# Attention output turned by a transfer instead of by matmuls, with the sum before the first layer norm gathered in PSUM

## The chip, the cores and the metric

The kernel runs on one core of one Trainium2 chip. The metric is the device time of one execution in microseconds. A core has five engines that run side by side and meet only at semaphores: TensorE (matmuls, PE in the profile), VectorE (DVE), ScalarE (ACT), GpSimd (POOL) and SyncE (SP), which here issues all transfers. TensorE writes to PSUM, eight banks of 512 float32 columns for each of 128 partitions; GpSimd and the transfers work on the core's other memory alone.

## The reference

The input is `x` of 4 x 1024 tokens with 128 channels, in bfloat16. Cut to what matters:

```
q, k, v = x @ Wq.T + bq, x @ Wk.T + bk, x @ Wv.T + bv      # 16 heads of 64
q, k = rope(q), rope(k)
out = softmax(q @ k.T / 8) @ v                              # per batch and head
x = layernorm(x + out_of_all_heads @ Wo.T + bo)             # (1)
shared = silu(x @ s1.T) * (x @ s2.T) @ s3.T                 # 512 hidden
gates = sigmoid(x @ router.T), the best 2 of 8 (with a bias for the choice) kept
routed = sum over experts of (silu(h1) * h2 * gate) @ w3    # 8 experts of 128
x = layernorm(x + shared + routed)                          # (2)
```

The change concerns line (1): what happens between the attention's output and the normalised `x`.

## The kernel before, in words

The work is written by hand, one stream of instructions for each engine, with semaphores between them. There are three stages.

**Attention.** There are 64 heads (4 batches x 16), walked in order; two neighbouring heads are a pair. A head takes 16 steps `s`. In each step TensorE computes a block of transposed scores (line 446, tile `pE`), of which ScalarE takes the exponential (line 930, `prob`), and a product of it with `v` (line 398, `pO`). In every even step TensorE also computes a row block of plain scores for a later head (line 370, tile `ring`), of which VectorE takes the maximum (line 676). This runs 13 row blocks ahead, so the first row block of head g+2 comes in step 6 of head g, the fourth pair of `ring` matmuls of that head. It reads the operands `qk_aug`, which transfers on SP's queue spread out of `qk_rope` (function `spread`, lines 304 and 306). SP's order within two heads is: `spread` of the first half at an even head, `spread` of the second half, `swap` of `k` (line 298), `maxima` (line 310), then in the odd head `swap` of `q` and `maxima`. GpSimd does the rotation (lines 1010, 1015, 1022) and divides the output of each head by its sum (`scale`, line 1002) into `arena`, where the layout is token in the partition and head and channel along the row.

**Projection, first layer norm, router.** The 4096 tokens are 32 tiles of 128, in eight groups of four. For each tile TensorE turns the eight 128x128 blocks of `arena` over with matmuls against the identity (`b1_tr`, line 506), ScalarE copies them out of PSUM (line 963), TensorE multiplies them by `Wo` and adds a fixed row (`b1_proj`, lines 513 and 515), and VectorE adds `x` (line 743) and takes the statistics (line 736). Once per group VectorE aggregates the statistics (line 724), GpSimd adds epsilon (line 1070) and takes the power -1/2 (line 1072), VectorE forms the shift (line 730) and normalises four tiles (line 753). TensorE turns the normalised tiles over (`x1_tr`, line 535), VectorE casts them to bfloat16 for the router (line 717), ScalarE copies them as float32 for the feed-forward part (line 956), and TensorE computes the router's logits (line 544). The fixed row (lines 521 and 522, copied at 948, subtracted at 710) and the splitting of the router's weights into three bfloat16 parts (lines 759 to 767) are done once. The turned blocks go to `ring`; `projected` names four places in three banks:

```
projected = [pO[:, 0:D], pE[:, 2, 0:D], pE[:, 1, 0:D], pE[:, 2, 0:D]]
```

The order of VectorE in a group is:

```
for u in range(GT):
    dve.tensor_tensor(sum1[:, u, :], projected[u], xtok[...], ALU.add)   # waits for y_full
    b1_stat(G, u - 1)
moments(G + 1)          # aggregate
x1tb_evac(G - 1)        # cast of the group before
shifts(G + 1)           # waits for GpSimd
for u in range(GT):
    dve.tensor_scalar(x1[...], sum1[:, u, :], rstd, shift, ...)
```

**Feed-forward part.** For each of the eight groups TensorE does 12 blocks of up products (line 604) and 12 of down products (line 617); ScalarE takes the silu (line 986), VectorE the product (line 780) and the weighted sums, and the second layer norm runs as the first, with the same lines 1070, 1072 and 730, and the aggregate at line 814. The choice of the experts runs on VectorE beside the first group (lines 843 to 865).

Of the kernel before, what the change touches and what calls it, by code (L numbers as in the profile page):

```python
# [24 lines left out]
ALU = mybir.AluOpType  # L25
# [89 lines left out]
def build(nc, a, out):  # L115

    ctx = ExitStack()
    with ctx:
# [10 lines left out]
        arena = sb("arena", [P, ARENA + NH * DH], BF16)  # L129
        attn_t = arena[:, 0:ARENA].rearrange("p (t c) -> p t c", t=NT)  # L130
# [31 lines left out]
        eps = sb("eps", [P, GT], F32)  # L162
        power = sb("power", [P, GT], F32)
# [18 lines left out]
        sum1 = sb("sum1", [P, GT, D], F32)  # L182
        attn_tr = qk_raw
# [3 lines left out]
        mv = sb("mv", [P, GT, 2], F32)  # L187
        var = sb("var", [P, GT], F32)
        rstd = sb("rstd", [P, GT], F32)
        shift = sb("shift", [P, GT], F32)  # L190
        x1T = sb("x1T", [P, NB * S], F32R)
        x1Tb = qk_cos[:].rearrange("p a s -> p (a s)")
# [15 lines left out]
        projected = [pO[:, 0:D], pE[:, 2, 0:D], pE[:, 1, 0:D], pE[:, 2, 0:D]]  # L208
# [41 lines left out]
        tr_full = sem("tr_full")  # L250
        tr_done = sem("tr_done")
        y_full = sem("y_full")
        sum1_done = sem("sum1_done")
        stat_done = sem("stat_done")
        mv_done = sem("mv_done")
        rstd_done = sem("rstd_done")
        var_done = sem("var_done")
# [26 lines left out]
        def _(sp):  # L284
# [48 lines left out]

            for g in range(NB * NH):
# [32 lines left out]
        def _(pe):  # L367
# [133 lines left out]
            pe.wait_ge(scaled, NH)  # L501
            pe.wait_ge(ld_b, 112)

            def b1_tr(T, r):
                for c in range(PAIRS):
                    mm = pe.matmul(ring[:, r, c * P:c * P + P], attn_t[:, T, c * P:c * P + P], ident[:],
                                   start=True, stop=True, skip_group_check=True)
                mm.then_inc(tr_full, 1)

            def b1_proj(u):  # L510
                o = projected[u]
                for c in range(PAIRS):
                    pe.matmul(o, attn_tr[:, u % 2, c * P:c * P + P], wo[:, c, :],
                              start=(c == 0), stop=False, skip_group_check=True)
                pe.matmul(o, share[:], crow[:], start=False, stop=True, skip_group_check=True).then_inc(y_full, 1)

            def fixed_row():

                pe.wait_ge(bvb_done, 1)
                for c in range(PAIRS):  # L520
                    pe.matmul(pE[:, 0, 0:D], bvb[:, c, :], wo[:, c, :], start=(c == 0), stop=False)
                pe.matmul(pE[:, 0, 0:D], ones[:], bo[:], start=False, stop=True).then_inc(c_full, 1)

            pe.wait_ge(max_done, NB * NH * KT)
            pe.wait_ge(e_done, ENTRIES)
            pe.wait_ge(out_copied, NB * NH * 2)
            b1_tr(0, 0)
            fixed_row()

            def x1_tr(G):  # L530

                if not (G == 0):
                    pe.wait_ge(x1t_r, G)
                for u in range(GT):
                    mm = pe.matmul(pE[:, 0, u * P:u * P + P], x1[:, G * GT + u, :], ident[:],
                                   start=True, stop=True, skip_group_check=True)
                mm.then_inc(x1t_full, 1)

            def router(G):

                pe.wait_ge(x1t_b, G + 1)
                for u in range(GT):
                    for part in range(3):
                        mm = pe.matmul(pO[:, bass.ds(D + (G * GT + u) * NE, NE)],
                                       x1Tb[:, u * P:u * P + P], rw[:, part, :],
# [3 lines left out]
            def b1_group(G, last=False):  # L549
                begin = G == 0  # L550

                pe.wait_ge(scaled, NB * NH if last else ((G + 1) // 2 + 1) * NH)
                for u in range(GT):
                    T = G * GT + u
                    if not (last and u == GT - 1):
                        if not (begin and u == 0):
                            pe.wait_ge(tr_done, T)
                        b1_tr(T + 1, (u + 1) % 2)
                    if u == 3 and not begin:
                        pe.wait_ge(x1_done, G)  # L560
                        x1_tr(G - 1)
                    pe.wait_ge(tr_done, T + 1)
                    if u == 3:
                        pe.wait_ge(sum1_done, T - 1)
                    elif not begin:
                        pe.wait_ge(sum1_done, T - (1 if u == 1 else 3))
                    if begin and u == 0:
                        pe.wait_ge(c_done, 2)
                    b1_proj(u)
                if not (G < 2):  # L570
                    router(G - 2)

            b1_group(0)
            b1_group(1)
            pe.wait_ge(r_split, 5)
            for G in range(2, NG - 1):
                b1_group(G)
            b1_group(NG - 1, True)
            pe.wait_ge(sum1_done, NT)
            router(NG - 2)  # L580
            pe.wait_ge(x1_done, NG)
            x1_tr(NG - 1)
            router(NG - 1)
# [6 lines left out]
            pe.wait_ge(sum1_done, NT)  # L590
# [51 lines left out]
        def _(dve):  # L642
# [9 lines left out]
            dve.memset(eps[:], EPS)  # L652
# [54 lines left out]

            dve.wait_ge(ld_b, 112)
            dve.wait_ge(c_done, 1)
            dve.tensor_tensor(crow[P // 2:, :], pE[P // 2:, 0, 0:D], crow[P // 2:, :], ALU.subtract).then_inc(c_done, 1)  # L710

            def x1tb_evac(G):

                dve.wait_ge(x1t_full, G + 1)
                if not (G == 0):
                    dve.wait_ge(logit_full, G)
                dve.tensor_copy(x1Tb[:, 0:512], pE[:, 0, :]).then_inc(x1t_b, 1)

            def moments(count):

                dve.wait_ge(stat_done, count * GT)
                dve.memset(spacer[:], 0.0)
                for u in range(GT):
                    ins = dve.bn_aggr(mv[:, u, :], stat[:, u, :])
                ins.then_inc(mv_done, 1)

            def shifts(count):

                dve.wait_ge(rstd_done, count)
                dve.scalar_tensor_tensor(shift[:], mv[:, :, 0], -1.0, rstd[:], ALU.mult,  # L730
                                         ALU.mult).then_inc(shift_done, 1)
                dve.wait_ge(shift_done, count)

            def b1_stat(G, u):
                dve.wait_ge(sum1_done, G * GT + u + 1)
                dve.bn_stats(stat[:, u, :], sum1[:, u, :]).then_inc(stat_done, 1)

            def b1_group(G):
                if not (G == 0):
                    dve.wait_ge(x1_done, G)  # L740
                for u in range(GT):
                    dve.wait_ge(y_full, G * GT + u + 1)
                    dve.tensor_tensor(sum1[:, u, :], projected[u], xtok[:, G * GT + u, :],
                                      ALU.add).then_inc(sum1_done, 1)
                    if u:
                        b1_stat(G, u - 1)
                b1_stat(G, GT - 1)
                moments(G + 1)
                if not (G == 0):
                    x1tb_evac(G - 1)  # L750
                shifts(G + 1)
                for u in range(GT):
                    ins = dve.tensor_scalar(x1[:, G * GT + u, :], sum1[:, u, :], rstd[:, u:u + 1],  # L753
                                            shift[:, u:u + 1], ALU.mult, ALU.add)
                ins.then_inc(x1_done, 1)

            b1_group(0)

            dve.tensor_copy(rw[:, 0, :], raw_rw[:]).then_inc(r_split, 1)
            dve.wait_ge(r_split, 1)  # L760
            dve.tensor_tensor(rw_rest[:, 0, :], raw_rw[:], rw[:, 0, :], ALU.subtract).then_inc(r_split, 1)
            dve.wait_ge(r_split, 2)
            dve.tensor_copy(rw[:, 1, :], rw_rest[:, 0, :]).then_inc(r_split, 1)
            dve.wait_ge(r_split, 3)
            dve.tensor_tensor(rw_rest[:, 1, :], rw_rest[:, 0, :], rw[:, 1, :], ALU.subtract).then_inc(r_split, 1)
            dve.wait_ge(r_split, 4)
            dve.tensor_copy(rw[:, 2, :], rw_rest[:, 1, :]).then_inc(r_split, 1)
            for G in range(1, NG):
                b1_group(G)
            x1tb_evac(NG - 1)  # L770
# [11 lines left out]
            def down(G, c, gp, first):  # L782
# [18 lines left out]
                else:  # L801
# [8 lines left out]
                    if u == GT - 1:  # L810
                        dve.wait_ge(ac, n + CHAIN)
                        dve.memset(spacer[:], 0.0)
                        for v in range(GT):
                            ins = dve.bn_aggr(mv[:, v, :], stat[:, v, :])  # L814
                        ins.then_inc(mv_done, 1)

            def finish(G, gp):

# [309 lines left out]
```

## Time and profile before

| | us |
|---|---|
| median of 3 runs | 943.62 (943.08 to 944.17) |
| the profiled execution | 944.93 |
| its span in the trace | 943.1 |

| engine | busy us | share of the span | instructions |
|---|---|---|---|
| TensorE | 889.5 | 94% | 8425 |
| VectorE | 866.8 | 92% | 1423 |
| ScalarE | 735.0 | 78% | 1415 |
| GpSimd | 494.4 | 52% | 352 |

The profiled execution is one of its own, a little above the median. The span reaches from the first to the last instruction; 1.8 us of the execution lie around it. The share of an engine is a mean over stages that have different limits, so the stages have to be read apart. The granted clock is TensorE's, as a share of full speed: 1.0 is 2.4 GHz and 0.5 is 1.2 GHz.

### The profile page before, as it was taken

What the parts mean: (1) busy time and instruction counts of PE and PEld (TensorE: products, weight loads), DVE (VectorE), ACT (ScalarE), POOL (GpSimd) and SP (SyncE); (2) the same over time, 40 slices, a digit from 0 to 9 for tenths busy, and PEclk for the clock granted to TensorE, in tenths of its full rate; (3) what the DMA queues carried; (4) which work ended last, traced back from release to release, by engine and by line L of the source; (5) the groups of instructions that cost most, each with busy time, mean ns of one, the idle gap of its engine ahead of it and who ended that gap; (6) DMA issues with size and microseconds to landing.
All of it is one profiled execution on the core that took longest, in us unless ns stands there. A gap on an engine that the chain in (4) does not pass through costs nothing.

```text
span 943.1 us, 22737 instructions
## 1 busy us (share of the span) xinstructions
PE 889.5 (94%) x8425; PEld 563.6 (60%) x8425; DVE 866.8 (92%) x1423; ACT 735.0 (78%) x1415; POOL 494.4 (52%) x352
## 2 busy tenths in 40 slices
PE   4999999999999999999999999999988799999995
PEld 1355555555555555555555555555557669999995
DVE  6999999999999999999999999999937699999997
ACT  2599999999999999999999999999987643333330
POOL 2787767777676666776766677776052100000001
PEclk8799999999999999999999999999999899999998
DMA  6342222222222222222222222222110000000000
GB/s 168 96 107 71 57 57 48 57 46 47 49 56 57 57 49 56 47 47 46 57 53 57 52 58 47 47 47 46 24 35 2 2 1 13 12 13 12 12 12 23
DMA packets 26752, 43.46 MB, mean 46 GB/s; under 512 B 8466, under 2 KB 12562, under 8 KB 26514
## 3 DMA queue, kind: packets, MB, share of 16 engines
q1 hardware_dynamic: 26642, 42.01, 19.0%
q8 instruction: 67, 1.10, 0.5%
q14 instruction: 43, 0.35, 0.1%
HBM read 6.08 MB, written 2.10 MB: 9 GB/s over the span
## 4 chain that ended last, share of the span: by engine, by line
PE 61%; DVE 19%; ACT 9%; issue 8%; POOL 1%; DMA 1%; POOLq 0%; SPq 0%; DVEq 0%; ACTq 0%
PE pE L446 17%; PE ring L370 15%; DVE nmax L676 11%; PE pO L398 9%; ACT prob L930 8%; PE pE L604 4%; PE ring L604 4%; DVE o_sum L684 3%; PE pO L617 3%; PE pE L617 3%; PE ring L617 3%; PE pE L378 1%; POOL rstd L1072 1%; DVE xT L753 1%; DVE arena L780 1%
## 5 line engine op out<-in xcount | busy, mean ns | idle before, releaser
L676 DVE TENSOR_REDUCE nmax<-ring 128x1 bf16<-128x1024 f32 x512 | 604.7, 1214 | 6.0 <-PE ring L370 5.5
L930 ACT ACTIVATE prob<-pE 128x512 bf16<-128x512 f32 x1024 | 546.3, 613 | 32.5 <-PE pE L446 23.5
L446 PE MATMUL pE<-qk_aug 128*128 128x512 bf16 x1024 | 377.7, 382 | 9.2
L370 PE MATMUL ring<-qk_aug 128*128 128x512 bf16 x1024 | 311.3, 386 | 15.5 <-DMA qk_aug<-qk_rope 6.1
L398 PEld LDWEIGHTS pO<-vt,prob 128*128 128x128 bf16 x4096 | 215.9, 98 | 127.8 <-ACT prob L930 0.6
L398 PE MATMUL pO<-vt,prob 128*128 128x65 bf16 x4096 | 249.7, 193 | 0.4 <-ACT prob L930 0.4
L1022 POOL TENSOR_TENSOR qk_rope<-qk_cos,qk_swap 128x1024 bf16<-128x1024 bf16 x62 | 131.6, 2123 | 149.6 <-DMA qk_aug<-qk_aug 115.9
L1010 POOL TENSOR_TENSOR qk_cos<-qk_raw,cos 128x1024 bf16<-128x1024 bf16 x62 | 131.7, 2123 | 40.6 <-ACT qk_raw L901 28.7
L370 PEld LDWEIGHTS ring<-qk_aug 128*128 128x128 bf16 x1024 | 93.4, 98 | 99.2 <-DVE nmax L676 40.9
L1015 POOL TENSOR_TENSOR qk_swap<-qk_swap,sin 128x1024 bf16<-128x1024 bf16 x62 | 131.6, 2124 | 6.3 <-DMA qk_swap<-qk_raw 6.3
L446 PEld LDWEIGHTS pE<-qk_aug 128*128 128x128 bf16 x1024 | 94.8, 97 | 65.1 <-ACT prob L930 39.4
L1070 POOL TENSOR_TENSOR var<-mv,eps 128x4 f32<-128x4 f32 x16 | 3.2, 201 | 216.5 <-DVE mv L814 182.1
L901 ACT ACTIVATE qk_raw<-pE,bcol 128x512 bf16<-128x512 f32 x120 | 83.3, 694 | 3.6 <-PE pE L378 0.8
L1002 POOL TENSOR_TENSOR arena<-o_sum,recip 128x512 bf16<-128x512 f32 x64 | 66.9, 1045 | 29.6 <-DVE recip L688 29.6
L684 DVE COPY o_sum<-pO 128x260 f32<-128x260 f32 x128 | 54.8, 428 | 29.9 <-PE pO L398 23.7
L986 ACT ACTIVATE prob<-ring 128x512 f32<-128x512 f32 x48 | 28.7, 597 | 55.6 <-PE ring L604 55.6
L986 ACT ACTIVATE prob<-pE 128x512 f32<-128x512 f32 x48 | 28.7, 597 | 55.5 <-PE pE L604 55.5
L378 PE MATMUL pE<-xT,wqkv 128*128 128x512 bf16 x120 | 45.7, 381 | 0.0
L604 PE MATMUL pE<-x1T,w_hi 128*128 128x512 f32 x96 | 43.1, 449 | 0.8 <-DVE arena L780 0.4
L604 PE MATMUL ring<-x1T,w_hi 128*128 128x512 f32 x96 | 42.2, 439 | 0.4 <-DVE arena L780 0.4
L896 ACT ACTIVATE vt<-pE 128x512 bf16<-128x512 f32 x62 | 40.1, 647 | 0.0
L604 PE MATMUL pE<-x1T,w_lo 128*128 128x512 f32 x96 | 38.6, 403 | 0.0
(107 smaller groups left out, 840.8 us busy)
## 6 DMA issues: line engine op xcount, KB each, us to landing
qk_swap<-qk_raw SPq DMA_DIRECT2D x128, 128.0 KB, 2.3
qk_aug<-qk_rope SPq DMA_DIRECT2D x128, 128.0 KB, 2.3
out_dram<-arena SPq DMA_DIRECT2D x8, 256.0 KB, 2.3
raw_w<-in_w_upT SPq DMA_DIRECT2D x4, 384.0 KB, 3.6
qk_aug<-nmax_t SPq DMA_DIRECT2D x64, 2.0 KB
xtok<-in_xtok SPq DMA_DIRECT2D x1, 1024.0 KB
qk_aug<-qk_aug SPq DMA_DIRECT2D x62, 2.0 KB, 1.9
xT<-in_xT SPq DMA_DIRECT2D x1, 768.0 KB, 5.7
```

The lines of the kernel that those rows point to most:

```text
L370: mm = pe.matmul(ring[:, r, half * 512:half * 512 + 512], q_aug[:, par, h, q * P:q * P + P], k_aug[:, par, h, half * 512:half * 512 + 512] ...
L398: mm = pe.matmul(o_view[:, q, :], prob[:, kt, q * P:q * P + P], vt[:, par, kt, h, :], start=(kt == 0 and q == 0), stop=(kt == KT - 1), ski ...
L446: pe.matmul(pE[:, at % SLOTS, :], k_aug[:, par, h, kt * P:kt * P + P], q_aug[:, par, h, qh * HALF:qh * HALF + HALF], start=True, stop=True ...
L604: mm = pe.matmul(H[c % 2][k], (w_hi, w_lo)[part][:, b, :], x1T[:, bass.ts(G, 512)], start=(part == 0), stop=(part == 1))
L617: mm = pe.matmul(o, hid[:, gp, blk, u * P:u * P + P], w3[:, blk, :], start=(part < 2 or b == 0), stop=(part < 2 or b == 3), skip_group_che ...
L676: dve.tensor_reduce(nmax[:, hp, q:q + 1], ring[:, r, :], AX.X, ALU.max, negate=True).then_inc(max_done, 1)
L684: dve.tensor_copy(o_sum[:, hp, 4 * half:4 * half + 4, :], o_view).then_inc(out_copied, 1)
L901: act.activation(qk_raw[:, k, half * 512:half * 512 + 512], pE[:, slot, :], ACT.Identity, bias=bcol[:, k:k + 1]).then_inc(e_done, 1)
L930: act.activation(prob[:, s % PBUF, :], pE[:, at % SLOTS, :], ACT.Exp, scale=SCALE).then_inc(e_done, 1)
L1010: pool.tensor_tensor(qk_cos[:, k, :], qk_raw[:, k, :], cos[:], ALU.mult).then_inc(cos_done[k], 1)
L1015: pool.tensor_tensor(qk_swap[:, k, :], qk_swap[:, k, :], sin[:], ALU.mult).then_inc(sin_done[k], 1)
L1022: pool.tensor_tensor(qk_rope[:, k, :], qk_cos[:, k, :], qk_swap[:, k, :], ALU.add).then_inc(rope_done[k], 1)
```

## The change

Each pair of heads is scaled into a small buffer `stage` of two places, and SP turns it over with one transposing transfer of 128 x 1024 bfloat16 values (256 KB), so `arena` now holds the attention output with the channel in the partition. The transposing matmuls and their copies go. The projection of a group of four tiles fills one PSUM bank, and four banks take turns; `x` is added by a matmul with the identity, and the fixed row is added in the same bank. VectorE takes the statistics from PSUM, adds epsilon itself, and ScalarE normalises out of PSUM. Two PSUM banks and two halves of the cast's target take turns for the turned `x1`. All three engines get a new order of the groups, with the later steps of a group in later turns of the loop. The splitting of the router's weights stands ahead of the stage.

```diff
+        attn_t = arena[:].rearrange("p (c t) -> p c t", c=PAIRS)
+        stage = sb("stage", [P, 2, KT, P], BF16)
-        projected = [pO[:, 0:D], pE[:, 2, 0:D], pE[:, 1, 0:D], pE[:, 2, 0:D]]
+        projected = [ring[:, 0, 0:512], ring[:, 0, 512:1024], ring[:, 1, 0:512], pE[:, 2, :]]
+        flipped = [ring[:, 1, 512:1024], pE[:, 0, :]]
+        row_c = pE[:, 1, 0:D]
...
+            def turn_over(n):
+                at = n // PAIRS * S
+                sp.wait_ge(scaled, 2 * n + 2)
+                sp.dma_start_transpose(attn_t[:, n % PAIRS, at:at + S].rearrange("p (k t) -> p k t", k=KT),
+                                       stage[:, n % 2].rearrange("p k c -> p (k c)")).then_inc(turned[n % 2], 16)
...
                     if kind == "m":
                         sp.wait_ge(e_done, entry(g, turn) + 2)
                         maxima((g + 1) // 2 % 2, (g + 1) % 2)
+                if g % 2 and n:
+                    turn_over(n - 1)
                 if g < 4:
                     load_later(g)
+            turn_over(NB * PAIRS - 1)
...
+            def b1_proj(G):
+                for par in range(2):
+                    pe.wait_ge(turned[par], (G // 2 + 1) * PAIRS // 2 * 16)
+                if G >= len(projected):
+                    pe.wait_ge(x1_done, G - len(projected) + 1)
+                for u in range(GT):
+                    T = G * GT + u
+                    o = projected[G % len(projected)][:, u * D:u * D + D]
+                    for c in range(PAIRS):
+                        pe.matmul(o, attn_t[:, c, T * P:T * P + P], wo[:, c, :],
+                                  start=(c == 0), stop=False, skip_group_check=True)
+                    pe.matmul(o, ident[:], xtok[:, T, :], start=False, stop=False, skip_group_check=True)
+                    if T == 0:
+                        pe.wait_ge(c_done, 2)
+                    mm = pe.matmul(o, share[:], crow[:], start=False, stop=True, skip_group_check=True)
+                mm.then_inc(y_full, 1)
             def x1_tr(G):
+                pe.wait_ge(x1_done, G + 1)
+                if G > 1:
+                    pe.wait_ge(x1t_r, G - 1)
...
+            for G in range(NG + 3):                     # TensorE
+                if G < NG:
+                    b1_proj(G)
+                if 0 <= G - 2 < NG:
+                    x1_tr(G - 2)
+                if G >= 3:
+                    router(G - 3)                       # waits for x1tb_evac(G - 3)
...
+            def variance(count):                        # VectorE
+                dve.wait_ge(mv_done, count)
+                dve.tensor_scalar(var[:, (count - 1) % 2, :], mv[:, (count - 1) % 2, :, 1], EPS, None,
+                                  ALU.add).then_inc(var_done, 1)
...
             def b1_group(G):
+                dve.wait_ge(y_full, G + 1)
                 for u in range(GT):
+                    ins = dve.bn_stats(stat[:, u, :], projected[G % len(projected)][:, u * D:u * D + D])
+                ins.then_inc(stat_done, 1)
                 moments(G + 1)                          # ends with variance(G + 1)
+            for G in range(NG + 3):
+                if G < NG:
+                    b1_group(G)
+                if 1 <= G <= NG:
+                    if G > 2:
+                        dve.wait_ge(x1_done, G - 2)
+                    shifts(G)
+                if G >= 3:
+                    x1tb_evac(G - 3)
...
+            for G in range(NG + 2):                     # ScalarE
+                if G < NG:
+                    act.wait_ge(shift_done, G + 1)
+                    for u in range(GT):
+                        ins = act.activation(x1[:, G * GT + u, :], projected[G % len(projected)][:, u * D:u * D + D],
+                                             ACT.Identity, bias=shift[:, G % 2, u:u + 1], scale=rstd[:, G % 2, u:u + 1])
+                    ins.then_inc(x1_done, 1)
+                if G >= 2:
+                    x1t_evac(G - 2)
...
             def scale(g, hp):                           # GpSimd
                 pool.wait_ge(rec_done, g + 1)
+                if g > 3 and g % 2 == 0:
+                    pool.wait_ge(turned[g // 2 % 2], g // 4 * 16)
+                to = stage[:, g // 2 % 2, :, g % 2 * DH:g % 2 * DH + DH]
...
-                pool.tensor_tensor(var[:], mv[:, :, 1], eps[:], ALU.add).then_inc(var_done, 1)
```

## Rows read from the trace of the kernel before

**Rows 1.** Windows: stretch, its length, busy us of each engine, granted clock, transfers.
```profile
100.00:700.00 600.00, 583.75 (x5919) 327.83 (x5919) 572.27 (x624) 570.58 (x1143) 411.36 (x274) 1.00 0.22 50
700.00:752.00 52.00, 41.93 (x686) 37.18 (x687) 33.81 (x160) 36.71 (x43) 10.75 (x17) 0.93 0.01 2
...
830.00:850.00 20.00, 20.00 (x134) 18.06 (x133) 19.16 (x63) 6.57 (x11) 1.21 (x2) 1.00 0.05 14
```

**Rows 2.** Timeline, one group of the projection stage: start us, duration us, what.
```profile
728.33 0.45 PE L544 MATMUL pO<-rw,qk_cos 128*128 128x8 bf16 x12
...
728.53 0.29 DVE L743 TENSOR_TENSOR sum<-pE,xtok 128x128 f32<-128x128 f32 x1 [0.26 <-PE pE L515]
...
728.73 0.47 DVE L736 BATCH_NORM_STATS2 stat<-sum 128x6 f32<-128x128 f32 x2
...
729.35 0.28 DVE L724 BATCH_NORM_AGGREGATE mv<-stat 128x2 f32<-128x6 f32 x3
...
729.54 0.66 DVE L717 CAST qk_cos<-pE 128x512 bf16<-128x512 f32 x1
...
729.99 1.01 POOL L1072 TENSOR_TENSOR rstd<-var,power 128x4 f32<-128x4 f32 x1
...
731.23 1.12 DVE L753 TENSOR_SCALAR xT<-sum,rstd,shift 128x128 bf16<-128x128 f32 x4
...
733.01 0.61 PE L513 MATMUL pE<-wo,qk_raw 128*128 128x128 bf16 x8 [0.21 <-DVE sum L743]
...
733.51 0.45 PE L544 MATMUL pO<-rw,qk_cos 128*128 128x8 bf16 x12
```

**Rows 3.** Timeline, the end of the stage and the first feed-forward matmul.
```profile
742.77 0.40 PE L535 MATMUL pE<-ident,xT 128*128 128x128 bf16 x4 [0.42 <-DVE xT L753]
...
747.95 0.61 PE L535 MATMUL pE<-ident,xT 128*128 128x128 bf16 x4 [1.59 <-DVE xT L753]
...
750.13 0.76 PE L604 MATMUL pE<-x1T,w_hi 128*128 128x512 f32 x1 [0.30 <-issue]
```

**Rows 4.** Timeline, the start of the stage, and the splits of the router's weights.
```profile
700.49 0.20 DVE L688 RECIPROCAL recip<-o_sum 128x8 f32<-128x8 f32 x1
...
701.85 0.28 ACT L948 ACTIVATE crow<-pE 128x128 bf16<-128x128 f32 x1 [2.21 <-PE pE L522]
...
710.75 0.16 DVE L759 CAST rw<-raw_rw 128x8 bf16<-128x8 f32 x1
...
711.55 0.17 DVE L767 CAST rw<-rw_rest 128x8 bf16<-128x8 f32 x1
```

**Rows 5.** Timeline at an even head's start, and two issue rows (KB each, us to landing).
```profile
409.02 1.19 SPq L304 DMA_DIRECT2D qk_aug<-qk_rope  x2
410.25 0.59 SPq L306 DMA_DIRECT2D qk_aug<-qk_aug  x1
...
415.20 2.13 POOL L1022 TENSOR_TENSOR qk_rope<-qk_cos,qk_swap 128x1024 bf16<-128x1024 bf16 x1 [5.03 <-DMA qk_aug<-qk_aug]
...
416.44 0.59 PE L370 MATMUL ring<-qk_aug 128*128 128x512 bf16 x2
...
qk_aug<-qk_rope SPq DMA_DIRECT2D x128, 128.0 KB, 2.3
...
qk_aug<-qk_aug SPq DMA_DIRECT2D x62, 2.0 KB, 1.9
```

**Rows 6.** Issue rows of 256 KB loads: KB each, us from issue to landing.
```profile
cos<-in_cos SPq DMA_DIRECT2D x1, 256.0 KB, 3.5
...
wqkv<-in_wvT SPq DMA_DIRECT2D x1, 256.0 KB, 4.6
```

**Rows 7.** Windows of TensorE alone: stretch, length, busy us, granted clock, transfers.
```profile
702.00:704.00 2.00, 1.27 (x23) 1.00 0.04 8
...
742.00:744.00 2.00, 1.36 (x25) 1.00 0.00 0
744.00:746.00 2.00, 0.43 (x17) 0.78 0.00 0
```

More of the change, by code:

```diff
@@ L181, in build @@
         raw_w = sb("raw_w", [P, 2 * NBLK, FH], F32)
-        sum1 = sb("sum1", [P, GT, D], F32)
-        attn_tr = qk_raw
         stat = sb("stat", [P, GT, 6], F32)
         spacer = sb("spacer", [P, 1], F32)
[L187 to L190, printed above, removed]
+        mv = sb("mv", [P, 2, GT, 2], F32)
+        power = sb("power", [P, GT], F32)
+        var = sb("var", [P, 2, GT], F32)
+        rstd = sb("rstd", [P, 2, GT], F32)
+        shift = sb("shift", [P, 2, GT], F32)
         x1T = sb("x1T", [P, NB * S], F32R)
-        x1Tb = qk_cos[:].rearrange("p a s -> p (a s)")
+        x1Tb = qk_cos[:, :, 0:512]
         sig, sel, sig1, gate = (
@@ L498, in _ @@
                     pv_mm(1, 1, 1, k)
-            pe.wait_ge(scaled, NH)
             pe.wait_ge(ld_b, 112)
[L504 to L515, printed above, removed]
+            pe.wait_ge(max_done, NB * NH * KT)
+            pe.wait_ge(e_done, ENTRIES)
+            pe.wait_ge(out_copied, NB * NH * 2)
             def fixed_row():
@@ L542, in router @@
                 for u in range(GT):
+                    at = D + (G * GT + u) * NE
                     for part in range(3):
-                        mm = pe.matmul(pO[:, bass.ds(D + (G * GT + u) * NE, NE)],
-                                       x1Tb[:, u * P:u * P + P], rw[:, part, :],
+                        mm = pe.matmul(pO[:, at:at + NE], x1Tb[:, G % 2, u * P:u * P + P], rw[:, part, :],
                                        start=(part == 0), stop=(part == 2), skip_group_check=True)
                 mm.then_inc(logit_full, 1)
[L549 to L574, printed above, removed]
-            pe.wait_ge(r_split, 5)
[L576 to L583, printed above, removed]
+            fixed_row()
+            pe.wait_ge(r_split, 5)
+            for G in range(NG + 3):
[5 more added lines that the diff above has]
+                    router(G - 3)
             pe.wait_ge(w_split, 2)
@@ L727, in shifts @@
             def shifts(count):
+                k = (count - 1) % 2
                 dve.wait_ge(rstd_done, count)
-                dve.scalar_tensor_tensor(shift[:], mv[:, :, 0], -1.0, rstd[:], ALU.mult,
+                dve.scalar_tensor_tensor(shift[:, k, :], mv[:, k, :, 0], -1.0, rstd[:, k, :], ALU.mult,
                                          ALU.mult).then_inc(shift_done, 1)
[L732 to L736, printed above, removed]
@@ L738, in b1_group @@
             def b1_group(G):
-                if not (G == 0):
-                    dve.wait_ge(x1_done, G)
+                dve.wait_ge(y_full, G + 1)
                 for u in range(GT):
[L742 to L747, printed above, removed]
@@ L748, in b1_group @@
-                moments(G + 1)
[L749 to L769, printed above, removed]
@@ L1065, in _ @@
                 scale(g, g % 2)
-            for G in range(0, 2 * NG):
-                pool.wait_ge(mv_done, G + 1)
-                pool.tensor_tensor(var[:], mv[:, :, 1], eps[:], ALU.add).then_inc(var_done, 1)
+            for G in range(2 * NG):
                 pool.wait_ge(var_done, G + 1)
-                pool.tensor_tensor(rstd[:], var[:], power[:], ALU.pow).then_inc(rstd_done, 1)
+                if G > 1:
+                    pool.wait_ge(shift_done, G - 1)
+                    pool.wait_ge(x1_done, min(G - 1, NG))
+                    if G - 2 >= NG:
+                        pool.wait_ge(out_ready, G - 1 - NG)
+                pool.tensor_tensor(rstd[:, G % 2, :], var[:, G % 2, :], power[:], ALU.pow).then_inc(rstd_done, 1)
 _IN = ["xT", "xtok", "wqT", "wkT", "wvT", "bqT", "bkT", "bvT", "bo", "woT", "w_upT", "w_downT", "rwT",
```

83 lines of the change are left out of this document (32 added, 51 removed).

## The prediction

> **What bounds the kernel now.** I read the windows by stage first. From 100 to 700 us VectorE and TensorE are busy 95 and 97% of the time and the matrix clock is full: the attention, some 660 us that the change does not mean to touch. In the projection stage, 700 to 752 us, no engine is full: TensorE 42 of 52, VectorE 34, ScalarE 37. From 830 us the feed-forward part has TensorE at 20.0 of 20 and VectorE at 19.2 [rows 1]. So the projection stage is bound by hand-offs, and the timeline shows which. From the router matmuls of one group to those of the next it is 5.18 us (728.33 to 733.51), eight times over. The chain is VectorE sum, statistics, aggregate, GpSimd var and rstd (1.01 us, idle time for VectorE but for one cast of 0.66), four normalising operations (1.12 us), and only then the next sums, which hold up the next projection [rows 2]. At the end another chain without overlap follows: transpose, cast, copy, and the first feed-forward matmul at 750.13 [rows 3]. That start is the number to move; what follows it is rigid.
>
> **The stage, part by part.** Gone are 256 TensorE transposes of the attention output (eight a tile) and their 32 ScalarE copies, the 32 additions of x and the 32 normalising operations on VectorE, and GpSimd's eight var operations. New on TensorE are 32 matmuls with the identity that add x. A group is then 4 x 10 matmuls of 128 columns. Eight take 0.45 us from the first start to the next instruction (733.01, with the share matmul, to the router at 733.51 is nine in 0.50) [rows 2], 0.056 each, so 40 take 2.25 us; the four transposes of x1 take 0.22 and the router's twelve 0.30. TensorE needs 2.8 us a group, against 5.18 now. If nothing else bound it, eight groups would take 22 us.
>
> But something does. The new order on TensorE is projection of G, transposes of G-2, router of G-3. The router of G-3 waits for VectorE's cast of G-3, and VectorE does this cast only after the statistics of G, which wait for the projection of G. So the projection of G, the work of VectorE and the router of G-3 stand end to end, and the projection of G+1 is queued behind that router. One turn of the loop, in rows: four bn_stats 0.2 apart, the last 0.28 long: 0.88; aggregate with its hand-off 0.42; the variance addition, a small operation like the router's splits that stand 0.2 apart [rows 4]: 0.10 to 0.20 before the next can start; shift 0.12 to 0.2; cast 0.66; together 2.2 us. Then 0.14 to TensorE, router 0.30, projection 2.25, and 0.19 from the last matmul's start to VectorE (hand-offs of the size of the 0.15 between 729.20 and 729.35): 5.1 us. The steady period hardly changes from 5.18.
>
> The gain is at the ends, because four banks let the first groups go without that wait. Start: the last reciprocal is at 700.49; the five splits of the router's weights, now ahead of the stage, take 1.0 us (they stand at 710.75 to 711.7 now), so TensorE can begin at 701.8. The fixed row, its copy of 0.28 and the subtraction fit beside that [rows 4]. Projection 0 ends at 704.2, 1 at 706.5, 2 at 708.7. The transposes of group 0 wait for its x1: end of projection 1, plus 1.55 to its shift, 0.16, and four ScalarE operations of 128 columns, for which I take the 0.28 of the copy of crow [rows 4], so 1.1 us: 709.4. Projection 3 ends at 712.0. From there four periods of 5.1: projection 7 ends at 732.3. End: shift of group 7 behind GpSimd's 1.01 us at 734.9; ScalarE then has a copy, four normalisations and another copy in a row, to 737.3, which hold up the transposes of group 7 (its bank); 0.45 for these, cast 0.7, copy 0.6: 739.2. The first feed-forward matmul then comes at 739.5 and not at 750.1: **-10.6 us**.
>
> **The matrix clock.** Today it stays full through the stage because TensorE is busy 80 to 90% of it. It falls to 0.50 between 744 and 746, where TensorE had been busy 0.43 of 2 us after 1.36 in the two before; between 702 and 704 it was busy 1.27 of 2 and the clock held [rows 7]. In the new loop TensorE rests about 2.3 us in every 5.1. So I expect the clock to fall in some of groups 4 to 7. Four transposes of 128 columns take 0.40 us at the full clock and 0.61 at the half [rows 3], 0.053 more each, so a cold group of 40 costs 2.1 us more. None cold: 0; all four cold: +8.4. The rows lie on both sides and I take half: **+4.2**. The feed-forward part starts cold either way, as today.
>
> **The feed-forward part.** Each of its eight groups gets VectorE's variance operation in place of GpSimd's var. The last chain is as long as before (0.20 on GpSimd against 0.16 to 0.2 on VectorE). Inside, about 0.25 us more per group meets 0.84 us of idle VectorE in 20 [rows 1]: 0 if hidden, 2.0 if nothing is. I take **+0.5**.
>
> **The attention.** Here the change adds a transfer of 256 KB, inside the core's memory, for each of 32 pairs, on SP's queue. From the fourth head on it stands behind the maxima of an odd head, ahead of the spreads of the next even head. Its own wait, for the two heads' scaling, is met long before (the head that it waits for ended one and a half heads earlier). GpSimd's new wait, for the pair two before, has over a head of margin. The slot on SP matters. The spread of the first half starts at 409.02, its third transfer at 410.25, which lands 1.9 us later, at 412.2. The first matmul that needs it is the ring pair that starts at 416.44, the fourth of its head [rows 5]. So the slack is about **4.1 us**; all 29 later places have the same order. What the transposing transfer takes of it no row shows. From below: the 0.6 us of a plain issue. From above: eight issues, one for each block of 128 columns, of 0.6 to 0.7 us, so 5.6, if it is drawn up block by block. The nearest rows by size are the 256 KB loads, which land after 3.5 and 4.6 us [rows 6] where 128 KB take 2.3 [rows 5]. The second spread and the swap after it have more room, and GpSimd, which waits for the second spread, idles 5.0 us there today, so it has that much room before its own work is late [rows 5]. I take 1.2 to 2.5 us: hidden, **0**. If the 5.6 were true, 1.5 us x 29 = 44 us would come on top. The last pair's transfer is issued at 702 and is wanted by projection 6, after 720: nothing.
>
> The Trainium skill, "VectorE: DVE Perf Modes", The three transpose paths, gives the transposing transfer of one 128x128 block 1309 ns, and 390 ns for TensorE's. By that, eight blocks in sequence would hold the rings 10.5 us and the delay past the slack would be 6.4 us a pair, an estimate of +185 us. "Advanced Engine Details and Errata", X-Bar Transpose (TRN2), says on the other hand that these transfers are as fast as plain ones; by that nothing is late. No row here decides between them.
>
> **Sum.** -10.6 + 4.2 + 0.5 = -5.9 on the span of 943.1, so 937.2. Around the span the profiled execution had 1.8 us more (944.93), which gives 939.0. That execution stood 1.3 above the median of 943.62, so in terms of the median: 937.7.
>
> **Rivals.**
> (a) The clock holds. Same chain without the 4.2: 933.5. For it: 1.27 busy of 2 at full clock from 702 to 704 [rows 7]. Against: the fall at 745. Bounds 932 to 934.
> (b) All of groups 4 to 7 run cold: 942, still faster, by under 2 us.
> (c) The loop is shorter than I trace it: the cast gets done before the next statistics and TensorE's 2.8 us become the period, eight groups in 22 us. The stage would end near 731: about 926. Against: the written order on VectorE.
> (d) Slower. The transposing transfer delays the first spread of each even head by more than its 4.1 us of slack, and TensorE then stands at the fourth ring pair, VectorE behind it, 29 times. The stage's gain is used up at 5.9 / 29 = 0.2 us a pair, so it decides from a delay of 4.3 us. At 5.6 it is 944 + 38 = about 980. If the rings take 10 us, over 1100. For it: no such transfer is in the trace, SP's issues are 0.6 us even for simple ones, and SP is the queue on which the spreads sit. Against: 4.1 us is seven plain issues.
>
> **Chances.** Forecast with a part of the groups cold 0.45 (935 to 941), (a) 0.17, (b) 0.10, (c) 0.05, (d) 0.23, of which 0.07 below 952. Forecast 937.7; the range 930 to 952 leaves out (c) and most of (d), about 0.2. Within 0.2% (1.9 us, what a measurement of this kernel can tell) lies a part of (b) and of (d): 0.08. Slower 0.20, faster 0.72.
>
> **What would show it.** Right: the spacing of the router groups stays near 5.1 us while the first three projections are 2.3 apart; the cast ends before each router; the first feed-forward matmul comes near 740 to 744; granted clock below 1 in windows between 714 and 735; SP's transposing rows shorter than 4 us and no wait of the ring matmuls for a DMA between 100 and 690 us, where the period of a pair stays 21.1 us. Wrong: that wait appears, or the attention ends later than 700.3; or the router spacing is near 3; or it is above 6 at full clock.

## The result and the profile after

| | before | after |
|---|---|---|
| median of 5 runs, us | 943.65 (943.08 to 944.18) | 939.19 (938.12 to 939.99) |
| span of the profiled execution, us | 943.1 | 936.4 |
| last reciprocal of the attention, us from the start | 700.49 | 699.80 |
| first feed-forward matmul, us from the start | 750.13 | 742.80 |

The ratio is 0.9946, 95% interval 0.9935 to 0.9957: faster by 0.54%. The forecast was 937.7. The span shrank by 6.7 us: 6.6 in the projection stage (from the last reciprocal to the first feed-forward matmul: 49.64 us before, 43.00 after), 0.7 in the attention, and the feed-forward part took 0.6 more (192.97 to 193.60). The medians differ by 4.5 us only: the profiled execution before (944.93) stood 1.3 above its median, the one after (938.28) 0.9 below. The 0.7 of the attention cannot be put down to the change: in the traces of e1, e2, e3 and e6 to e10 below it ends anywhere from 699.61 to 701.62.

The windows of the kernel after; columns as in [rows 1].
```profile
100.00:693.00 593.00, 577.39 (x5848) 324.16 (x5846) 570.95 (x622) 563.49 (x1131) 406.71 (x273) 1.00 0.30 62
...
702.00:712.00 10.00, 9.03 (x162) 8.86 (x160) 4.49 (x32) 3.01 (x8) 3.04 (x3) 1.00 0.38 107
712.00:722.00 10.00, 5.89 (x104) 5.55 (x102) 4.21 (x24) 3.98 (x10) 2.01 (x2) 0.93 0.01 2
722.00:732.00 10.00, 6.03 (x95) 5.59 (x94) 4.28 (x24) 3.93 (x10) 2.01 (x2) 0.84 0.01 2
732.00:742.00 10.00, 5.41 (x82) 5.03 (x81) 4.32 (x16) 4.46 (x13) 1.01 (x1) 0.67 0.00 0
```
TensorE is busy for 9.0 of the first ten microseconds of the stage, when four banks are free, and then 54 to 60% of the time. The attention is as it was. The granted clock, which before was 1.00 up to 744 us, sinks from stretch to stretch.

One turn of the new loop, from the timeline; it answers to [rows 2].
```profile
714.40 0.46 PE L555 MATMUL pO<-rw,qk_cos 128*128 128x8 bf16 x12 [2.05 <-DVE qk_cos L712]
714.71 0.61 PE L531 MATMUL ring<-wo,arena 128*128 128x128 bf16 x8
...
716.94 0.39 PE L545 MATMUL ring<-ident,xT 128*128 128x128 bf16 x4
717.14 0.89 DVE L739 BATCH_NORM_STATS2 stat<-ring 128x6 f32<-128x128 f32 x4 [2.80 <-PE ring L536]
...
718.17 0.28 DVE L719 BATCH_NORM_AGGREGATE mv<-stat 128x2 f32<-128x6 f32 x3
718.49 0.17 DVE L726 TENSOR_SCALAR var<-mv 128x4 f32<-128x4 f32 x1
718.57 0.16 DVE L733 SCALAR_TENSOR_TENSOR shift<-mv,rstd 128x4 f32<-128x4 f32 x1
718.65 0.68 DVE L712 CAST qk_cos<-pE 128x512 bf16<-128x512 f32 x1
...
718.76 1.50 ACT L942 ACTIVATE xT<-pE,shift,rstd 128x128 bf16<-128x128 f32 x4 [3.00 <-DVE shift L733]
719.39 0.46 PE L555 MATMUL pO<-rw,qk_cos 128*128 128x8 bf16 x12 [2.06 <-DVE qk_cos L712]
```
Read it as a ring: the router (714.40) frees TensorE for the projection, whose end lets VectorE start its statistics (717.14); variance, shift and cast follow without a gap; the cast ends at 719.33 and the next router comes at 719.39. TensorE idles 2.06 us, VectorE 2.80 us, each waiting for the other. The period is 4.99 us against 5.18 before.

The later routers of the same timeline, and a projection (eight matmuls a row) that runs at half the clock:
```profile
720.26 0.78 PE L531 MATMUL ring<-wo,arena 128*128 128x128 bf16 x8
...
721.04 1.06 PE L531 MATMUL ring<-wo,arena 128*128 128x128 bf16 x8
...
725.69 0.46 PE L555 MATMUL pO<-rw,qk_cos 128*128 128x8 bf16 x12 [1.89 <-DVE qk_cos L712]
...
730.71 0.47 PE L555 MATMUL pO<-rw,qk_cos 128*128 128x8 bf16 x12 [2.09 <-DVE qk_cos L712]
...
737.24 0.46 PE L555 MATMUL pO<-rw,qk_cos 128*128 128x8 bf16 x12 [2.09 <-DVE qk_cos L712]
```
The spacings are 4.99, 6.30, 5.02 and 6.53. The two long ones hold the rows of 1.06 us for eight matmuls that take 0.61 at the full clock.

The transposing transfer on SP's queue, at the same place as [rows 5] (the fourth row is the second spread, 2.62 us after the first):
```profile
408.24 1.26 SPq L336 DMA_TRANSPOSE arena<-stage  x1
409.61 1.94 SPq L302 DMA_DIRECT2D qk_aug<-qk_rope  x2
411.59 0.59 SPq L304 DMA_DIRECT2D qk_aug<-qk_aug  x1
412.23 1.22 SPq L302 DMA_DIRECT2D qk_aug<-qk_rope  x2
```
and its own summary, issue in ns and landing in us (least, median, greatest):
```profile
L336 SPq DMA_TRANSPOSE arena<-stage x32: 1231/1266/1481, 72.2 to 701.2; - x32
...
DMA to landing us min/median/max: 3.0/3.1/5.0
```
It holds SP for 1.27 us and lands after 3.1. The swap of `q` stands at 404.05 and 425.13: the pair takes 21.08 us, as before (404.77 and 425.84, 21.07). No matmul of the scores waits for a transfer between 100 and 690 us.

### The profile page after: what moved, and what is told of

The parts are those of the page before. It is cut to its first block, busy times and chain, and to the rows that moved or that the text cites. A ratio compares the mean times of both kernels' runs of the same rounds, so it can differ in the third digit from the quotient of the medians.

```text
span 936.4 us, 22240 instructions
## 1 busy us (share of the span) xinstructions
PE 872.4 (93%) x8201; PEld 553.4 (59%) x8201; DVE 852.5 (91%) x1374; ACT 715.8 (76%) x1415; POOL 490.9 (52%) x336
## 3 DMA queue, kind: packets, MB, share of 16 engines
q8 instruction: 65, 1.06, 0.5%
## 4 chain that ended last, share of the span: by engine, by line
PE 46%; issue 27%; DVE 16%; ACT 9%; DMA 1%; SPq 0%; POOL 0%; POOLq 0%; DVEq 0%; ACTq 0%
PE pE L454 17%; PE ring L378 16%; DVE nmax L658 11%; PE pO L406 9%; ACT prob L914 8%; DVE o_sum L666 3%; PE pE L386 1%; PE ring L531 1%; DVE stat L739 1%; PE pE L531 1%; PE pE L392 0%; DMA qk_aug<-qk_aug 0%; DMA xT<-in_xT 0%; PE pE L401 0%; ACT xT L942 0%
## 5 line engine op out<-in xcount | busy, mean ns | idle before, releaser
L378 PE MATMUL ring<-qk_aug 128*128 128x512 bf16 x1024 | 306.4, 381 | 19.7 <-DMA qk_aug<-qk_rope 6.2
L1052 POOL TENSOR_TENSOR rstd<-var,power 128x4 f32<-128x4 f32 x16 | 16.1, 1008 | 214.6 <-DVE var L726 192.0
L977 POOL TENSOR_TENSOR stage<-o_sum,recip 128x512 bf16<-128x512 f32 x64 | 66.8, 1044 | 29.1 <-DVE recip L670 29.1
L761 DVE TENSOR_TENSOR arena<-prob,pE 128x512 f32<-128x512 f32 x48 | 32.8, 683 | 6.9 <-ACT prob L960 5.5
```

What stands on the lines that cost most here:

```text
L378: mm = pe.matmul(ring[:, r, half * 512:half * 512 + 512], q_aug[:, par, h, q * P:q * P + P], k_aug[:, par, h, half * 512:half * 512 + 512] ...
L977: pool.tensor_tensor(to, o_sum[:, hp, :, 0:DH], recip[:, hp, :].unsqueeze(2).to_broadcast([P, KT, DH]), ALU.mult).then_inc(scaled, 1)
```

## The experiments

The plain copy (e7) leaves out the turning; all others compute what the changed kernel computes. The ratios are to the kernel before, run on the same chip.

**The cast first (e1).** Undoes the order that I took to be the bound.
```diff
+                if G >= 3:
+                    x1tb_evac(G - 3)
                 if G < NG:
                     b1_group(G)
                 ...
                     shifts(G)
-                if G >= 3:
-                    x1tb_evac(G - 3)
```


> VectorE does the cast of group G-3 ahead of the statistics of group G; nothing else is changed. My theory (the written order puts projection G, VectorE's work and router G-3 end to end): the router no longer waits for the statistics, the spacing of the routers falls from 5.0 us (6.3 and 6.5 where the clock is half) to about 3.0, bound by the loop projection, statistics, shift, ScalarE's four, transposes over two groups; the clock stays full in the loop; five periods at 2.0 us less and 2.8 us of cold time gone: 926 to 929. Rival (the statistics, GpSimd and ScalarE chain binds the loop, the cast's place does not matter): spacing stays above 4.5 and the time above 935.

Measured: 929.88 us, ratio 0.9847 (0.9825 to 0.9868). The theory holds. Two lines of VectorE's order are worth more than the whole change: 9.3 us against 4.5. The routers, from its timeline:
```profile
714.00 0.45 PE L555 MATMUL pO<-rw,qk_cos 128*128 128x8 bf16 x12
717.96 0.45 PE L555 MATMUL pO<-rw,qk_cos 128*128 128x8 bf16 x12
720.72 0.45 PE L555 MATMUL pO<-rw,qk_cos 128*128 128x8 bf16 x12
724.68 0.45 PE L555 MATMUL pO<-rw,qk_cos 128*128 128x8 bf16 x12
```
None waits for the cast. The spacings alternate between 2.76 (TensorE's own work, as worked out) and 3.96, a mean of 3.36 and not 3.0, and the time came out 1 us above the range given (on another chip, e10 below, the same kernel took 928.81). The longer one has a second wait that I had not counted:
```profile
724.46 0.38 PE L545 MATMUL ring<-ident,xT 128*128 128x128 bf16 x4 [1.04 <-ACT x1T L936]
```

**Filling the rest of the loop (e2).** Takes away the idle time and leaves everything else.
```diff
+                if 3 <= G < NG:
+                    for _ in range(34):
+                        pe.matmul(pE[:, 1, D:2 * D], ident[:], ident[:], start=True, stop=True, ...)
                 if G >= 3:
                     router(G - 3)
```


> TensorE gets 34 matmuls of 128 columns on the identity, into a free place that nobody reads, between the transposes and the router of turns 3 to 7 of the loop, where it now waits about 2.2 us. Theory (the two router spacings of 6.3 and 6.5 are half-clock time from the rest in the loop, and cost 2.8 us): the granted clock is 1.0 to the end of projection 7, all spacings are 5.0 to 5.1, the time is 936 to 937. Rival (the long spacings have another cause, or the clock falls anyway): 939 or more.

Measured: 937.60 us, ratio 0.9926 (0.9904 to 0.9948). The routers, from its timeline:
```profile
716.88 0.46 PE L556 MATMUL pO<-rw,qk_cos 128*128 128x8 bf16 x12 [0.16 <-DVE qk_cos L717]
721.87 0.46 PE L556 MATMUL pO<-rw,qk_cos 128*128 128x8 bf16 x12 [0.16 <-DVE qk_cos L717]
726.89 0.46 PE L556 MATMUL pO<-rw,qk_cos 128*128 128x8 bf16 x12 [0.19 <-DVE qk_cos L717]
731.91 0.46 PE L556 MATMUL pO<-rw,qk_cos 128*128 128x8 bf16 x12 [0.19 <-DVE qk_cos L717]
736.93 0.46 PE L556 MATMUL pO<-rw,qk_cos 128*128 128x8 bf16 x12 [0.19 <-DVE qk_cos L717]
```
All spacings are 4.99 to 5.02: four take 20.05 us where they took 22.84, so the half clock cost the loop of that execution 2.8 us. The traces show that; the whole times do not by themselves, since the intervals of the two ratios overlap, and the time is 0.6 us above the range that the theory gave. Its profiled execution started the stage colder (granted clock 0.86 from 700 to 712, where the changed kernel had 1.00) and lost 1.6 us there.

**Two banks (e3).**
```diff
-        projected = [ring[:, 0, 0:512], ring[:, 0, 512:1024], ring[:, 1, 0:512], pE[:, 2, :]]
+        projected = [ring[:, 0, 0:512], ring[:, 0, 512:1024]]
```


> The list of projection banks is cut from four to two; the rest of the change stands. Theory (the gain is at the ends, from the four banks that let the first groups run ahead): projections 2 and 3 now wait for ScalarE's normalisation of groups 0 and 1, each about 3.2 us after the projection before, and the steady period grows by 0.3 to 0.5: 5 to 8 us more, 944 to 947, that is no better than the kernel before. Rival (the gain is the removed transposes and copies as such, the bank count is incidental): within 1 us of 939.

Measured: 953.30 us, ratio 1.0100 (1.0077 to 1.0123). The direction is the theory's, 14 us over the changed kernel and not 5 to 8. Two rows of its timeline:
```profile
733.01 1.01 PE L531 MATMUL ring<-wo,arena 128*128 128x128 bf16 x8 [0.57 <-ACT xT L942]
...
736.16 0.61 PE L531 MATMUL ring<-wo,arena 128*128 128x128 bf16 x8
```
Ahead of the projection TensorE now idles 0.57 us until ScalarE's normalisation has freed the bank, as expected; but most of each projection runs at half the clock (granted 0.72 to 0.78 from 712 to 754), and the period is 6.9 to 7.3 us. I had left the clock out of that expectation. Of the 15.7 us that the stage of this trace is longer than in the changed kernel, 10.0 lie before the first router: the two waits of the fill, 3.3 and 2.9 us, which are the expected 6.2, and half clock in projections 0, 2 and 3. The other 5.6 are in the four turns of the loop. With two banks the change would have been a loss.

**Three and four transposing transfers a pair (e5, e4).** These grow the cost that I had put at nothing until it shows.
```diff
+                if n:
+                    sp.wait_ge(turned[(n - 1) % 2], ((n - 1) // 2 + 1) * 16 * TIMES)
                 sp.dma_start_transpose(attn_t[...], stage[:, n % 2]...).then_inc(turned[n % 2], 16)
+                for i, k in enumerate(EXTRA):       # [8, 8] or [8, 8, 7] blocks
+                    sp.dma_start_transpose(spare[:, 8 * i:8 * i + k],
+                                           stage[:, n % 2, 0:k]...).then_inc(turned[n % 2], 16)
```


> The same with three transposing transfers a pair. Theory: a delay of 4.1 to 4.9 us, at the edge of the slack: 0 to 0.8 us at 29 places, 939 to 962. Rival (slack much larger): within 1 us of 939. Rival (rings held for the time to landing, 9.3 us): over 1080.

> Each pair's transposing transfer is followed by three more of the same source into a spare tile that nobody reads (the last one 7/8 of the size). Theory (about 4.1 us of slack before the fourth ring pair of an even head, and a transposing transfer takes 1.4 us of SP's queue): the delay of the first spread is about 5.5 us and up to 0.75 for the slower issue after it, past the slack by 1.4 to 2.2 us at 29 places: 40 to 62 us more, 980 to 1002. Rival (the slack is much larger, since VectorE and ScalarE have work in hand): 939 to 945. Rival (the transfers hold the rings for the 3.1 us to landing each): over 1100.

SP also waits here for the transfers of the pair before, which were issued some 21 us earlier. Measured: 954.81 us with three, ratio 1.0111 (1.0096 to 1.0127), which is 15.6 above the changed kernel; 1007.6 with four (997.5 to 1011.3), ratio 1.0656 (1.0608 to 1.0705), 68 above it. So the slack was real and about as large as read. With three, SP's timeline has the maxima end at 417.31 and the first spread at 422.26, a delay of 4.9 us:
```profile
416.62 0.69 SPq L311 DMA_DIRECT2D qk_aug<-nmax_t  x1
417.41 1.26 SPq L341 DMA_TRANSPOSE arena<-stage  x1
418.71 3.45 SPq L344 DMA_TRANSPOSE spare<-stage  x2
422.26 1.20 SPq L305 DMA_DIRECT2D qk_aug<-qk_rope  x2
```
At this place 4.9 less 4.1 is 0.8 us, and the fourth ring pair comes 0.75 us later after the maxima than before. At 29 places that would be 23 and not 15.6: these two extra transfers are slower than most (the next pair's hold SP for 2.71 us, a delay of 4.1). The list of waits (us in total, times, longest), first for three and then for four, shows the new wait at the predicted matmul, at 20 places for three and at 28 of 29 for four:
```profile
PEld ring L386 <- DMA qk_aug<-qk_aug: 16.5, 20, 2.1
```
```profile
PEld ring L386 <- DMA qk_aug<-qk_aug: 54.8, 28, 3.1
```
With four the sum of 40 to 62 was 6 us short. The price of a transfer is not the reason: a further one holds SP for 1.33 us in the median (1.24 to 2.47). The attention ends 66 us later, 11 more than the waits in the list; where these 11 go stays open, beyond that the granted clock from 100 to 690 us was 0.98 there and 1.00 with three.

**A plain copy in its place (e7).** The transfer moves the same 256 KB unturned.
```diff
-                sp.dma_start_transpose(attn_t[...].rearrange("p (k t) -> p k t", k=KT), stage[:, n % 2]...)
+                sp.dma_start(attn_t[...].rearrange("p (k t) -> p k t", k=KT), stage[:, n % 2])
```


> The transfer of each pair is a plain copy of the same 256 KB to the same place, not turned over, so the projection's input is not the reference's. Theory (the transposing transfer is hidden): SP's issue falls from 1.27 to about 0.6 us, the time is that of the changed kernel, 938 to 940. Rival (transposing costs the attention something that no wait names): 1 us or more faster.

Measured: 940.04 us, ratio 0.9956 (0.9943 to 0.9968), the same as the changed kernel. Its issue takes 0.48 us and it lands after 2.3:
```profile
L336 SPq DMA_DIRECT2D arena<-stage x32: 482/484/962, 72.4 to 701.0; - x32
...
DMA to landing us min/median/max: 2.3/2.3/2.8
```
Turning costs 0.8 us of SP and 0.8 us of latency a pair, and all of it is hidden: the attention ends at 699.61, with the turning at 699.80.

**The clock at the start of the feed-forward part (e6, e8).** Both have the cast first and matmuls that nobody reads after the last routers.
```diff
                 if G >= 3:
                     router(G - 3)
+                for _ in range(FILL.get(G, 0)):     # e6: 16 in turns 7 to 9; e8: 56, 20, 8, 6 in turns 7 to 10
+                    pe.matmul(pE[:, 1, D:2 * D], ident[:], ident[:], start=True, stop=True, ...)
```


> As the kernel with the cast first, and in turns 7 to 9 of the loop TensorE does 16 matmuls on the identity after the router, into a place that nobody reads, so that its clock is still full when the feed-forward part begins. Theory: the first twelve feed-forward matmuls take 0.2 us less each and the last transposes and routers run at the full clock: 2 to 3 us below the kernel with the cast first, 924 to 926. Rival (the start of the feed-forward part hangs on VectorE and ScalarE, so the half clock costs nothing): the same time as with the cast first.

> The cast first, and TensorE does matmuls on the identity that nobody reads after the routers of turns 7 to 10: 56, 20, 8 and 6, so that the rest of 3.3 us that the smaller filling left open is closed too. Theory (the half clock at the start of the feed-forward part costs 2 to 2.5 us): the granted clock is 1.0 through it, the time 927 to 928.5. Rival (VectorE and ScalarE set the start's pace): 929.5 or more.

Measured: e6 930.39 us, ratio 0.9856 (0.9834 to 0.9878). It does not test its theory: a rest of 2.4 us after the first filling stayed open, and the clock fell at 732 all the same. e8 has the full clock in the first feed-forward matmul (0.47 us, in e1 0.77) and through the ten microseconds behind it: 928.44 us, ratio 0.9836 (0.9822 to 0.9849).
```profile
735.25 0.47 PE L591 MATMUL pE<-x1T,w_hi 128*128 128x512 f32 x1
```
```profile
735.26 0.77 PE L587 MATMUL pE<-x1T,w_hi 128*128 128x512 f32 x1 [0.35 <-ACT x1T L936]
```
That time lies in the range of the theory, but the cast first alone took 928.81 on the same chip (e10 below), and the two cannot be told apart. The traces decide, and neither side is right. TensorE's ninth product comes 2.0 us after the first in e8 and 3.6 in e1. ScalarE's first silu follows the load of its table at once in e8; in e1 it waits 0.71 us for TensorE:
```profile
736.61 0.60 ACT L964 ACTIVATE prob<-pE 128x512 f32<-128x512 f32 x1
```
```profile
737.34 0.60 ACT L960 ACTIVATE prob<-pE 128x512 f32<-128x512 f32 x1 [0.71 <-PE pE L587]
```
e8 keeps that lead through the last group's up products (the last into `pE` begins 165.98 us after the first feed-forward matmul, in e1 166.75). So of the 1.5 us that TensorE loses at half clock, 0.8 are hidden behind the table load and VectorE and some 0.75 are not. The two feed-forward parts are still of one length, 192.75 and 192.74 us, because e8 loses its lead at the end: in the last group TensorE rests 2.0 us, and then its clock falls to half for some 3 us, in e1 it does not.

**Cast and copy first (e9), with e1 once more beside it (e10).** In e9 ScalarE also does `x1t_evac(G - 2)` ahead of the normalisation of group G; e10 is e1's kernel.
```diff
+                if G >= 2:
+                    x1t_evac(G - 2)
                 if G < NG:
                     act.wait_ge(shift_done, G + 1)
                     ...
-                if G >= 2:
-                    x1t_evac(G - 2)
```


> The cast first on VectorE, and on ScalarE the float32 copy of group G-2 ahead of the normalisation of group G. With the cast first the transposes of every second group sat idle for 1.0 us until that copy had freed their bank. Theory: two groups take 0.6 to 0.7 us less, three times over, and one copy less stands at the end: 1.5 to 3 us below the kernel with the cast first on the same chip, 926.5 to 928.5. Rival (the normalisation, now behind the copy, is late by as much): no gain.

> The kernel with the cast first once more, as the yardstick on this chip: 929 to 931.

Measured on one chip: 928.72 (928.05 to 928.89) and 928.81 (928.72 to 929.99), ratios 0.9833 (0.9819 to 0.9847) and 0.9838 (0.9824 to 0.9852): no difference that can be told, e9 0.2 us above its range and e10 0.2 below its own. The stage did get shorter, 31.94 us from the last reciprocal to the first feed-forward matmul against 33.62, with spacings of 3.39 and 2.76. But the feed-forward part then took 193.58 us against 192.70. The longer half clock at its start (some 6 us against 4) is not what cost it: the last up product into `pE` begins 166.72 us after the first matmul in both. The 0.9 us are lost in the last group, where e9's clock falls to half after the rest of 2.0 us and e10's does not. Whether e9 does so in every execution is not known.

## Why the prediction was right

**The loop.** The step "the projection of G, the work of VectorE and the router of G-3 stand end to end" was right: a period of 5.1 was worked out, 4.99 measured, and e1 removes it by moving the cast alone.

**The ends.** -10.6 at the full clock was the term; 9.6 came. With e2's loop, and without the 1.6 us that e2 lost to its cold start, the stage at the full clock would be 40.1 against 49.6. Projection 3 ends 12.1 us after the last reciprocal where 11.5 was worked out, four periods take 20.05 where 20.3 was, and from the end of projection 7 to the first feed-forward matmul it is 7.9 where 7.2 was. Two of the causes can be named. The four normalisations on ScalarE take 1.50 us, where I had put 1.1 by the copy of `crow` (0.28): with scale and shift taken per partition each has 0.46. And the third small split of the router's weights took 0.90 us in place of 0.17 (below). e3 shows that the gain needs more than two banks; how much of it each end holds no run isolates. (The spacing of 5.18 before stands five times in the trace and not eight; nothing rests on it.)

**The clock.** +4.2 was a half between none and all cold. The profiled execution has two of the four turns part cold, 2.8 us in the loop, and e2 shows the cause. Other executions with the same loop differ: the spacings are 4.99, 6.44, 6.09, 5.02 in e5, 4.99, 6.65, 6.65, 6.58 in e4 and 4.99, 5.88, 7.08, 7.08 in e7, that is 2.5, 4.8 and 5.0 us over the full clock. So +4.2 lies inside what the loop loses, and the profiled execution, with 2.8, is one of the better ones. That the sum of -6.4 is so near the -6.6 of the two traces is in part luck, an end 1 us too large against a clock 1.4 too large; by the medians the change gave 4.5 us where 5.9 was forecast. The mechanism was right, the size of the ends was not.

**The feed-forward part.** +0.5 met a measured +0.6, but nothing of it lies where the term put it. Inside the groups the variance operation costs nothing: the last up product into `pE` begins 166.70 us after the first feed-forward matmul before and 166.72 after.
```profile
916.83 0.40 PE L604 MATMUL pE<-x1T,w_hi 128*128 128x512 f32 x1
```
```profile
909.52 0.40 PE L587 MATMUL pE<-x1T,w_hi 128*128 128x512 f32 x1
```
In the last chain, from the last statistics to the issue of the last output, it is 3.45 us before and 3.37 after. The 0.6 us are 0.34 in the last group's down products and 0.37 behind the issue of the last output, less these 0.08; no run isolates either. What makes the lengths of the other traces differ is the clock in the last group, after a rest of TensorE of 2.0 us. Here are six microseconds from 174 us after the first feed-forward matmul (length, busy us, granted clock, transfers), in the changed kernel and in e10:
```profile
916.80:922.80 6.00, 4.41 (x25) 0.72 0.15 44
```
```profile
908.30:914.30 6.00, 4.40 (x35) 1.00 0.15 44
```
Where the clock falls there, the part takes 193.44 to 193.60 us (after, e2, e4, e5, e9), or 192.97 before; where it does not, 192.69 to 192.74 (e1, e3, e6, e7, e10). e8 has the fall and still 192.75, by its lead. Why it falls in some executions and not in others stays open.

**The attention.** The slack of 4.1 us, at the first spread and the fourth ring pair, held: one transfer changes nothing (1.27 us), three pass it. The value taken, 1.2 to 2.5 us, is what SP's queue shows: in the rows above the first spread comes 1.3 us later after the swap of `q` than before, its third transfer 2.1 us. The Trainium skill's two statements weighed there come out so: "as fast as regular DMAs" (Advanced Engine Details and Errata, X-Bar Transpose (TRN2)) is not quite what is seen, 1.27 and 3.1 us against 0.48 and 2.3 for the plain copy of the same bytes; and eight times the 1309 ns of "VectorE: DVE Perf Modes" (The three transpose paths) is no model for one transfer of eight blocks.

**The rivals.** (a) and (b), clock never and always low in the loop, are both refuted by the spacings, of which none of the four executions above has all short or all long; (c) is what e1 nearly reaches, 929.9 against the 926 given, once the written order is changed; (d) is what the fourth transfer brings.

## What to carry to other kernels

When a loop is pipelined over three engines, walk one turn in each engine's written order and ask which late step sits behind an early step of a newer group: here a 0.7 us cast behind the newest statistics held the loop at 5.0 us, and moving it gave 9 us where the rebuilt stage had given 4.5. More buffers shorten the fill, and with two banks each turn waited for a bank too; once no turn waits for one, as with four here, the ring is as long as its order makes it. A transfer added to a queue is free up to the slack of what is queued behind it, and that slack can be read to within a microsecond from two rows before anything is built; and an engine freed of work may lose part of the gain to its own clock. Two parts of one length in two traces need not be equal inside: e8's lead of 0.75 us and its loss at the end showed only when the two traces were laid side by side from the first feed-forward matmul.

## What the runs showed of the hardware

A VectorE cast of 8 columns that took 0.17 us alone took 0.90 us in all eleven traces in which it started beside a GpSimd `tensor_tensor` of 1.07 us, and ended as that ended. This is the pair in the changed kernel:
```profile
700.09 1.07 POOL L977 TENSOR_TENSOR stage<-o_sum,recip 128x512 bf16<-128x512 f32 x1 [2.73 <-DVE recip L670]
700.28 0.90 DVE L696 CAST rw<-rw_rest 128x8 bf16<-128x8 f32 x1
```
The subtraction ahead of it, which began as GpSimd did, took its usual 0.17, and the cast of 512 columns out of PSUM beside GpSimd's power of 1.01 us takes 0.68 (before 0.66). Whether the data type, the memory or the kind of operation makes the difference was not tried. The slow cast delayed the first projection by 0.7 us.

A transposing transfer of 128 x 1024 bfloat16 values inside the core's memory holds SP for 1.27 us (1.23 to 1.48) and lands 3.1 us after its issue (3.0 to 5.0); further ones right behind it hold SP for 1.33 us each in the median, the slowest for 2.5.

A rest of TensorE of 2.0 us in its last group was followed by half the clock for some 3 us in seven of the twelve traces and by the full clock in five.
